# Experts of a transformer block: items seven deep at a 19-step pace, and eight instead of four rows of up weights in two parts

**Trace summary.** How to read it: one execution, slowest core, us unless ns; L and a number is a source line. 1 busy time by engine, 2 the same in 40 slices (tenths; PEclk the granted TensorE clock), 3 DMA queues, 4 the chain that set the end, 5 groups by cost and what they waited for, 6 DMA issues and landing times.

```text
span 326.9 us, 7472 instructions; the slowest of 8 cores (323.3 to 326.9 us)
## 1 busy us (share of the span) xinstructions
PE 301.5 (92%) x2322; PEld 279.7 (86%) x2322; DVE 237.9 (73%) x543; ACT 215.7 (66%) x557; POOL 56.8 (17%) x86
## 2 busy tenths in 40 slices
PE   3898996999999999979999899998999999999795
PEld 3777786888899999869999799987999999998685
DVE  2979798666766667456566577799976776789953
ACT  1497767467687888456664328987888878689200
POOL 4012006100333333001210001122334321000000
PEclk9999998999999999999999999997999999999979
DMA  6959200664699999708897201408799997313101
GB/s 148 304 194 152 44 4 0 139 201 146 174 256 273 235 263 256 225 1 189 206 236 207 68 3 32 98 7 160 149 227 213 223 186 139 120 65 130 64 2 65
DMA packets 18582, 47.44 MB, mean 145 GB/s; under 512 B 2032, under 2 KB 3312, under 8 KB 18416
## 3 DMA queue, kind: packets, MB, share of 16 engines
q0 software_dynamic: 10368, 21.17, 33.4%
q1 hardware_dynamic: 8176, 25.79, 24.6%
HBM read 46.43 MB, written 0.53 MB: 144 GB/s over the span
## 4 chain that ended last, share of the span: by engine, by line
PE 67%; DVE 15%; issue 8%; ACT 7%; DMA 1%; DVEq 0%; ACTq 0%
PE psum L95 43%; PE psum L1290 11%; PE psum L1309 4%; ACT e_v L1370 3%; DVE tokens L523 2%; DVE m_z L374 2%; PE psum L1069 1%; DMA m_inputs<-mix 1%; DVE e_v L1465 1%; PE psum L1254 1%; PE psum L712 1%; DVE w_low L206 1%; DVE e_v L1460 1%; PE psum L610 1%; ACT t_exp L888 1%
## 5 line engine op out<-in xcount | busy, mean ns | idle before, releaser
L1370 ACT ACTIVATE e_v<-e_second,e_first 128x128 f32<-128x128 f32 x224 | 68.6, 393 | 0.0
L1460 DVE SCALAR_TENSOR_TENSOR e_v<-e_v,e_tau 128x512 f32<-128x512 f32 x64 | 46.8, 749 | 14.3 <-ACT e_v L1370 14.1
L1290 PE MATMUL psum<-e_w,w_raw 128*128 128x258 f32 x224 | 54.9, 389 | 0.0
L247 POOL DMA_DIRECT2D d_low<-down_rows x32 | 28.0, 876 | 136.8 <-ACT d_low L241 134.1
L95 PE MATMUL psum<-x_high,w_high 128*128 128x258 f32 x176 | 50.7, 288 | 1.1 <-DVE w_low L206 1.1
L95 PE MATMUL psum<-x_low,w_high 128*128 128x258 f32 x176 | 49.8, 283 | 0.0
L95 PE MATMUL psum<-x_high,w_low 128*128 128x258 f32 x176 | 49.6, 282 | 0.0
L206 DVE TENSOR_TENSOR w_low<-w_raw,w_high 128x1024 fp32r<-128x1024 f32 x31 | 37.9, 1225 | 13.4 <-ACT w_high L201 13.4
L1290 PEld LDWEIGHTS psum<-e_w,w_raw 128*128 128x128 f32 x224 | 41.2, 194 | 4.9
L201 ACT CAST w_high<-w_raw 128x1024 fp32r<-128x1024 f32 x31 | 32.4, 1050 | 13.3 <-PE psum L95 9.3
L95 PE MATMUL psum<-x_high,d_high 128*128 128x258 f32 x128 | 40.4, 316 | 0.0
(11 more groups left out here) (239 smaller groups left out, 667.9 us busy)
## 6 DMA issues: line engine op xcount, KB each, us to landing
w_raw<-weights SPq DMA_DIRECT2D x47, 512.0 KB, 6.7
d_high<-down_rows POOLq DMA_DIRECT2D x32, 256.0 KB, 6.8
d_low<-down_rows POOLq DMA_DIRECT2D x32, 256.0 KB, 6.5
w_high<-weights POOLq DMA_DIRECT2D x3, 512.0 KB, 8.3
w_low<-weights POOLq DMA_DIRECT2D x3, 512.0 KB, 8.4
m_steps<-steps POOLq DMA_DIRECT2D x1, 1024.0 KB, 8.5
out<-tokens SPq DMA_DIRECT2D x4, 129.0 KB, 2.6
m_inputs<-mix SPq DMA_DIRECT2D x1, 259.0 KB, 3.8
```

The costliest lines, as they stand in the source:

```text
L247: pool.dma_start(self.L[:, c % self.SLOTS], self.source[c], accum_op=ALU.add).then_inc(self.lows[c % self.IN_FLIGHT], 16)
L1290: last = pe.matmul(o, stream.raw(u, part, f), self.WF[:, c % self.WS], start=start, stop=stop)
L1370: made = act.activation(self.V[:, i % self.VS, h, r], self.S2[:, y * KH + h], ACT.Identity, bias=self.S1[:, y * KH + h, rg * self.RG + r:r ...
L1460: dve.scalar_tensor_tensor(a, a, self.TAU[:, y * KH + h:y * KH + h + 1], a, ALU.is_ge, ALU.mult).then_inc(self.kept, 1)
```

**Old kernel.**

| what | before |
|---|---|
| time, median of 3 runs | 328.56 us (327.61 to 328.84) |
| profiled execution | 328.93 us |
| its span on the slowest core; all cores | 326.9 us; 323.3 to 326.9 us |
| busy share TensorE, VectorE, ScalarE | 92%, 73%, 66% |
| chain that ended last | PE 67%, DVE 15%, issue 8%, ACT 7% |
| 215 to 225 us | TensorE busy 7.81 us, granted clock 0.86 |
| 310 to 315 us | TensorE busy 4.79 us, granted clock 0.66 |
| last matmul ends | 323.2 us |
| VectorE: keep one head (L1460), add pairs (L1465), sums of an odd item (L1478) | 0.749, 1.22, 0.69 us each |
| ScalarE: sum of one head and row (L1370) | 224 of 0.39 us, 68.6 us busy in all |
| VectorE: weigh (L1552 and L1553) | 0.15 and 0.41 us |
| halves of a weight unit: high (L201, ScalarE), low (L206, VectorE) | 1.05 and 1.22 us |

**Computes.**

```python
h = tok(x, ...)                                  # 8 x 256 tokens x 512, by a sum over 64 complex states
h = concat([cls_tok, h], axis=1)                 # 257 tokens
h = h + attn(layernorm(h))                       # 16 heads of 128
h = h + ffn(layernorm(h))

def ffn(x):                                      # H = 4 heads, K = 8, E = 4096 experts, 128 keys
    q1, q2 = halves of (x @ Wq) per head
    s1, i1 = top_k(q1 @ keys[:, :, 0].T, K)
    s2, i2 = top_k(q2 @ keys[:, :, 1].T, K)
    final_scores, pk = top_k(s1[..., :, None] + s2[..., None, :], K)
    expert = (i1 * 128 + i2) at pk
    hidden = silu(x . e_down[expert]) * relu(final_scores)
    return sum over heads and K of hidden * e_up[expert]
```

**Change tried.**

- Items live in 7 buffers instead of 5 (VS). Their halves are made at 24 in 19 steps, and the last two at steps 19 and 21.
- The pair addition of item 1 comes right behind that item, ahead of the class token's chain, and no longer inside item 2.
- The search beyond the rows (8 index searches and four wide operations, two sums) leaves the stretch before step 0 and is spread over steps 2 to 9 of VectorE's loop; its result is waited for where the last items are extended.
- Four weight units (eight rows) are split in high and low parts instead of two; the fourth takes the slot of the first, once that has been used. The high parts of the weighed values of these rows are made by ScalarE, no longer by VectorE.

```diff
-LATE = UNITS - 2
+LATE = UNITS - 4
...
         if u >= LATE:
-            act.wait_ge(self.used, U_UP)
+            act.wait_ge(self.used, u - self.EARLY + 1 if u - self.EARLY >= LATE else U_UP)
...
-    VS, WS = 5, 3
+    VS, WS = 7, 3
     ITEMS_AHEAD = 3
-    ITEM_STEPS = 26
+    ITEM_STEPS = 19
+    LAST_STEPS = (20, 22)
+    SEARCH = 2
...
-        made = lambda steps: min(first + steps * (2 * self.ITEMS - first) // self.ITEM_STEPS, 2 * self.ITEMS)
+        early = 2 * self.ITEMS - len(self.LAST_STEPS)
+        made = lambda steps: min(first + steps * (early - first) // self.ITEM_STEPS, early) + sum(steps >= n for n in self.LAST_STEPS)
...
+            if c >= self.SPLIT_UP:
+                act.wait_ge(self.w_ready, c + 1)
+                if c - 2 >= self.SPLIT_UP:
+                    self.up_done(act, c - 2)
+                act.copy(self.WH[:, c % 2], self.WF[:, c % self.WS]).then_inc(self.w_high, 1)
             if c % 2 == 0 and LATE <= self.next_late(c) < UNITS:
                 stream.high(act, self.next_late(c))
...
                 dve.wait_ge(self.paired, i + 1)
+                dve.wait_ge(self.ext, 1)
...
             keep_chosen(i, 0)
-            if i:
+            if i and i != TT:
                 add_pairs(i - 1)
...
         choose_outer(1)
         choose_inner(1)
+        add_pairs(1)
...
-        dve.tensor_tensor(self.CHOSEN[:, 0:c].rearrange(f), self.CAND[:, 0:c].rearrange(f),
...
+        def search(step):
+
+            c, f = self.CLS, "p n a b -> p n (a b)"
+            if 0 <= step < 4:
+                for n in range(c * step // 4, c * (step + 1) // 4):
+                    last = dve.max_index(out=self.IDX[:, n], in_max=self.TOP[:, n, 0], in_values=self.S1[:, n])
+                last.then_inc(self.firsts, 1)
+            if step == 4:
...
+            if step == 5:
...
+            if step == 6:
...
+            if step == 7:
...
-        dve.wait_ge(self.picked, 1)
-        for y in range(TT):
-            last = dve.reduce_sum(self.EXT[:, y:y + 1], self.CHOSEN[:, y * KH:(y + 1) * KH].rearrange("p n a b -> p (n a b)"), AX.X)
-        last.then_inc(self.ext, 1)
...
                 dve.wait_ge(self.w_ready, c + 1)
-                dve.tensor_copy(self.WH[:, c % 2], self.WF[:, c % self.WS]).then_inc(self.w_high, 1)
                 dve.wait_ge(self.w_high, c - self.SPLIT_UP + 1)
                 dve.tensor_tensor(self.WL[:, c % 2], self.WF[:, c % self.WS], self.WH[:, c % 2].bitcast(F32),
                                   ALU.subtract).then_inc(self.w_low, 1)
+            search(c - self.SEARCH)
             for n in self.halves(c):
```

More of the change, by code:

```diff
@@ L1522, in vector @@
                                  ALU.mult, ALU.add).then_inc(self.class_v, 1)
-        f = "p n a b -> p n (a b)"
-        dve.tensor_tensor(self.CHOSEN[:, 0:c].rearrange(f), self.CAND[:, 0:c].rearrange(f),
[L1526 to L1537, removed]
+        def search(step):
[5 more added lines that the diff above has]
+            if step == 4:
+                dve.wait_ge(self.firsts, 4)
+                dve.tensor_scalar(self.BEYOND[:, 0:c], self.IDX[:, 0:c], float(ROWS), None, ALU.is_ge).then_inc(self.firsts, 1)
+                dve.tensor_tensor(self.CHOSEN[:, 0:c].rearrange(f), self.CAND[:, 0:c].rearrange(f),
+                                  wide(self.TAU[:, 0:c][:, :, None], [P, c, TOPK * TOPK]), ALU.is_ge).then_inc(self.marked, 1)
+            if step == 5:
+                dve.wait_ge(self.marked, 1)
+                dve.tensor_tensor(self.CHOSEN[:, 0:c], self.CHOSEN[:, 0:c], self.CAND[:, 0:c], ALU.mult).then_inc(self.marked, 1)
+            if step == 6:
+                dve.wait_ge(self.firsts, 5)
+                dve.wait_ge(self.marked, 2)
+                dve.tensor_tensor(self.CHOSEN[:, 0:c], self.CHOSEN[:, 0:c], wide(self.BEYOND[:, 0:c][:, :, :, None], [P, c, TOPK, TOPK]),
+                                  ALU.mult).then_inc(self.picked, 1)
+            if step == 7:
+                dve.wait_ge(self.picked, 1)
+                for y in range(TT):
+                    last = dve.reduce_sum(self.EXT[:, y:y + 1], self.CHOSEN[:, y * KH:(y + 1) * KH].rearrange("p n a b -> p (n a b)"), AX.X)
+                last.then_inc(self.ext, 1)
```

**Outcome.** Faster: a run takes 1.7% less time than it did.

| what | before | after |
|---|---|---|
| time, median | 328.53 us (327.61 to 328.84, 4 runs) | 322.7 us (322.28 to 322.95, 4 runs) |
| ratio | | 0.9826, 95% interval 0.9803 to 0.9848 |
| span of the slowest core in the profile | 326.9 us | 320.9 us |
| experts on TensorE, slowest core | 103.13 us | 97.07 us |
| experts on TensorE, least of the 8 cores | 100.63 us | 96.60 us |

"Experts on TensorE" is the time from the end of the last matmul ahead of the first transposes of gates to the end of the last matmul.

The account below looks back on a forecast made before the run. The prediction took TensorE to set the pace in the experts; its terms 3.8 + 3.0 + 1.2 - 0.5 = 7.5 us took 328.6 to 321.1 us, range 317.5 to 325.

Parts of the forecast that it names:

- The start: Start of the experts: adding item 1's pairs before the class chain removes gap and low clock, 2.1 + 1.7 = 3.8 us.
- The tail: TensorE's tail from 288.05 us: work moved ahead cuts the 4.5 us lost to about 1.5, gain 3.0 us.
- The split products: Experts: four more ups split save 4 x (1.74 - 1.45) = 1.2 us; both engines have room for conversions.
- The lag of VectorE: Eight steps with the search: VectorE needs 4.1 us against a 3.63 us pace; 0.5 us of lag charged.

**Why the prediction was mostly right, and where its sum was off.**

The forecast was 7.5 us faster, 328.6 to 321.1 us; measured were 5.8 us, 328.5 to 322.7. The main cause of the gain is the start of the experts. Before, VectorE made the search for expert indices beyond the 32 rows, 4.4 us of work, ahead of step 0, and TensorE stood still for 2.19 us behind it, and on the cores at full clock for another 0.52 us. With only that part of the change in the kernel (pair addition of item 1 early, search spread over eight later steps), the kernel took 0.9875 of the time before, 4.1 of the 5.8 us (2.6 to 5.7 by the interval); from the first transposes of gates to the last matmul ("the experts") TensorE took 97.55 us instead of 100.64 on cores at full clock. An item, in what follows, is the gate scores of 4 rows for 128 tokens.

| term | forecast | measured, core 1 of the profiles |
|---|---|---|
| wait at the start and the low clock behind it | 3.8 | 3.1 by the start alone, and 0.75 of clock: 3.85 |
| items earlier: waits and clock of the tail | 3.0 | 1.1 to 1.3 of waits (with a conversion moved to ScalarE), and 1.7 of clock: 2.8 to 3.0 |
| four more products split | 1.2 | -0.2 to -0.3 |
| VectorE's lag in the steps with the search | -0.5 | 0 |
| sum | 7.5 | 6.5 (experts: 103.13 to 96.64 us) |

The clock's shares come from the kernel before itself, whose experts took 100.6 us on four cores without a fall of the clock, 101.4 on one where it fell at the start, and 103.0 to 103.1 on three where it fell at the start and in the tail. Only on the slowest cores do waits and clock add up to the 6.5 us; between cores at full clock in both kernels the change is worth 100.6 - 96.6 = 4.0 us.

**The start: sum right by luck, cause half right.** The step said that the pair addition of item 1, moved ahead of the class token's chain, closes the wait. Moved alone, it made the kernel slower, 1.0066 of the time before: the wait went on to the third transposes and grew to 3.36 us, since VectorE still made the search, item 2 and two sums before the first weighing. So the search has to move. Whether the addition has to move as well is not shown: by the rows before, it would end in time without the 4.4 us of the search in front of it. The forecast had named the addition alone in its sum, though the change moved the search too. Its two terms were also both off and made up for each other: the wait, put at 2.1 us, was worth 3.1 us, in part because a second wait of 0.52 us went with it, and the low clock, put at 1.7 us, was worth 0.75 us.

**The tail: size near, cause wrong.** The forecast took 4.5 us as lost to waits and clock, left 1.5 us of it, and put that down to VectorE's crowded steps 18 and 19. Of waits, 2.4 us were left: 1.46 us at 290 us, in front of the transposes and behind the weighing, as described, and 0.9 us that come of the additional split products. The 1.5 us did not come from VectorE's own load. With nothing changed except that ScalarE makes the last silu behind the item sums of its step, the wait fell from 1.46 to 0.23 us and the experts from 96.6 to 95.3 us on six of eight cores. ScalarE works through its list in order: its sums stood behind a silu that waited 0.91 us for the last down product, and VectorE waited 0.89 and 0.41 us for the sums. The Trainium skill, "TensorE: Matmul & The Clock Gate", section "Architectural detail: the array is 16× 32×32, not 1× 128×128", says that ScalarE and VectorE take instructions strictly first in, first out; the trace agrees, with the silu at 283.52 us and the sums at 283.80. That the gain of the tail still came to about 3.0 us rests on the 1.7 us of clock, which only three of the eight cores had lost.

**The split products: the step that failed.** For four more up products split in high and low parts the forecast took 4 x (1.74 - 1.45) = 1.2 us, on the ground that both engines had room for the conversions. The products are that much shorter, but with two weight units (four rows) split instead of four the experts took 96.3 to 96.5 us, no more than with four (96.6 and up): the step gained nothing and lost 0.2 to 0.3 us. With the parts of the last four units made of 8 of their 1,024 columns each, TensorE's last stretch, from the wait at 290 us on, fell from 24.69 to 23.16 us. So the conversions eat the saving. A free share of an engine was not the point: high and low part of a unit are single instructions of 1.05 and 1.22 us, they stand in the queues in front of the conversions and weighings of 0.3 to 0.4 us that the next product needs, and two waits of 0.41 and 0.49 us come of it, with smaller delays. About a third of these 24.69 - 23.16 = 1.5 us is due to the conversion given to ScalarE, the high part of the weighed values: back on VectorE, it made the stretch 0.5 us shorter, for ScalarE had put it behind a unit's high part that waits for the fourth unit's slot.

**The lag of VectorE: charged for nothing.** By the mean durations VectorE was to need 4.1 us in steps of 3.63. It had no idle moment from 240 to 250 us, among the steps with the search, and TensorE had no wait there, nor anywhere from the first transposes to 290 us: the steps in hand covered the lag in full, and not in part.

**The rest.** Of the 6.5 us in core 1's experts, 6.0 show in its span and 5.8 in the time: the experts began 0.5 us earlier (219.5 instead of 220.0 us), and from the last matmul to the end of the span it took 4.8 us instead of 3.8. In the mean of the eight cores this last piece went from 3.8 to 4.4 us. Why it takes longer is open; no run was made for it.

**What to carry to other kernels.**

When a wait names one late instruction, look at all the work that stands before it and before the next one needed, and move that: a wait shifted by one step gains nothing. Before an engine with free share is given a conversion, look at what stands ahead of it in that engine's order and for what that waits; a long instruction, or one that waits for another engine, belongs behind the short ones on which TensorE depends. And where the metric is the slowest of several cores, a wait that costs the clock on some cores counts with that cost.

**What the runs showed of the hardware.**

The same wait cost different cores different amounts. In the kernel before, TensorE waited 2.2 us at the start on all eight cores; on four the granted clock fell to the 1.2 GHz level behind it (0.83 to 0.86 in the mean from 215 to 225 us), on four it stayed at 1.00. The wait of 2.04 us in the tail was followed by a fall on three cores. Cores 2 and 3 of that profile from 215 to 225 us (busy us of PE, PEld, DVE, ACT and POOL, granted clock, DMA share, GB/s):

```profile
215.00:225.00 10.00, 7.82 (x56) 7.63 (x55) 9.79 (x31) 7.50 (x25) 3.41 (x5) 0.86 0.53 91
```

```profile
215.00:225.00 10.00, 7.29 (x59) 6.87 (x58) 9.79 (x31) 8.59 (x29) 3.66 (x6) 1.00 0.53 106
```

At the start a fall cost only 0.75 us, in part because a core at full clock next waits 0.52 us for the weighing; in the tail it cost 1.7. With the pair addition moved alone, the wait of 3.36 us came with a fall on six of eight cores. Waits of 1.46 us stand on every core of the changed kernel, of the one with two split units, of the one with the last units' parts made of 8 columns and of the one with the high parts of values back on VectorE; behind none of them, on 32 cores, did a fall show. The Trainium skill, "TensorE: Matmul & The Clock Gate", section "Part 1: The HAM clock gate", says that the gate's activity check runs freely and is not aligned with the kernel, so that the moment of a change varies; the split between cores with the same wait agrees with that, and no run here shows the check itself.
